# Second feed-forward: the output scaling moved to ACT and POOL, and the gate product moved to POOL

## The chip, the cores and the metric

The kernel runs on one core of one Trainium2 chip. The metric is device time in microseconds of one execution of the whole program, the median of several runs. The engines are named as in the profile: PE (TensorE), DVE (VectorE), ACT (ScalarE), POOL (GpSimd), SP (SyncE, which issues DMAs).

## What is computed

The program is four decoder layers over x of shape (16, 128, 256), each an attention over a context and a feed-forward, with a layer norm ahead of each and a residual sum behind. The change lies in the feed-forward of the second layer, a gated one with emulated fp8 rounding:

```
def _reorder_quantize_x(x, idx):
    scale = jnp.max(jnp.abs(x)) / GLOBAL_DIV
    xr = (x / scale)[:, idx]
    scale_x = jnp.max(jnp.abs(xr), axis=1, keepdims=True) / FP8_MAX
    qx = _fp8(xr / scale_x)
    return (qx, scale_x, scale)
...
g = _qlinear(qx, sx, sc, w_gate, up_reorder_index, out_idx=down_reorder_index)
u = _qlinear(qx, sx, sc, w_up, up_reorder_index, out_idx=down_reorder_index)
t = jax.nn.silu(g) * u
qt, st, sct = _reorder_quantize_x(t, down_reorder_index)
y = _qlinear(qt, st, sct, w_down, down_reorder_index)
...
x = x + _L1_ffn_ref(_layernorm(x, axis=-1), ...)
```

The hidden width is 704, the model width 256.

## The kernel before

The residual X stays on the chip as 16 tiles of 128 rows by 256 columns. The program is a row of stages (`phases`), each a block in which every engine has its own instruction stream, written out in full and run strictly in order; engines meet through semaphores (`wait_ge`, `then_inc`), and a stage ends for all before the next begins. The order of work on an engine is therefore the order of the Python code. `layer1_ffn` is the stage of the change. It takes the 16 tiles one after the other in a software pipeline over i; on each engine some steps are for tile i and others for a tile ahead or behind.

One tile k goes through these steps (line numbers are those of the kernel before):

- Statistics for tile k: DVE bn_stats, bn_aggr and a sum (L544 to L548), then POOL's inverse root (L562, `root_pool`), three tiles ahead.
- `rows_in`: DVE normalises the row tile (L1706), takes the row's absolute maximum (L1708), scales it (L1710) and inverts it (L1712), two tiles ahead. ACT `scaled` divides by it (L1867).
- Rounding of the row tile to the fp8 grid, also two tiles ahead: DVE fold and spread of 256 columns (L1662, L1665) make a magic number, POOL adds it and subtracts it again (L1677, L1681, `rounded`).
- PE turns the tile (L1810), ACT copies it to SBUF (L1883), PE makes gate and up, 704 columns each (L1820).
- `gate_up`: DVE scales gate into G_ (L1725) and up into U_ (L1729), from PSUM. There is one buffer of each. ACT applies silu to G_ in place (L1887).
- `product`: DVE multiplies G_ and U_ into U_ (L1734), takes the absolute maximum (L1736), scales (L1738) and inverts it (L1740). ACT divides U_ by it into VH (L1893, `grown`).
- Rounding of the hidden row: DVE fold and spread of 704 columns (L1662, L1665, `hidden_round`), POOL add and subtract of 704 columns (L1685, L1689, `hidden`).
- PE turns it (L1829), ACT copies it (L1899, L1900), PE multiplies by the down weights (L1838).
- `result`, two tiles behind: DVE scales the output from PSUM into YD by the row's scale and the column scales `ws["d"]` (L1754), and adds it to X (L1756).

The order within iteration i on DVE is: statistics of i+3, gate_up(i), rows_in(i+2), product(i), rows_round(i+2), result(i-2), hidden_round(i). On POOL it is: root of i+3, rounded(i+2), hidden(i).

Of the kernel before, what the change touches and what calls it, by code (L numbers as in the profile page):

```python
# [9 lines left out]
ALU = mybir.AluOpType  # L10
ACT = mybir.ActivationFunctionType
# [3 lines left out]
TILES = 16  # L15
D = 256
# [144 lines left out]
def build(nc, ins, out, xrows, yrows):  # L161
    ctx = ExitStack()
    with ctx:
# [5 lines left out]
        def sems(prefix, names):  # L169
            made = {n: scope[-1].enter_context(nc.semaphore(prefix + "_" + n)) for n in names.split()}  # L170
            owned.extend(made.values())
            return made
# [7 lines left out]
        X = sb("X", [P, TILES, D])  # L180
# [4 lines left out]
        xn = sb("xn", [P, D])  # L185
# [374 lines left out]
        def root_pool(pool, S, k):  # L560
            pool.wait_ge(S["var"], k + 1)
            pool.tensor_tensor(RS[:, k:k + 1], VR[:, k:k + 1], mhalf[:, :], ALU.pow).then_inc(S["rstd"], 1)  # L562
# [1073 lines left out]
        def layer1_ffn():  # L1636

            S = sems("f1", "bn mv var rstd xn rsm vr rq mr rx xq xqT xqTs bc bcs qT qTs gu sg su sil u hsm vh hm hx tq tT tTs o y xo warm")  # L1640
            W = Down1(Arena(AFTER_A1))
            A = Arena(W.end)
            qT = {n: A.take(KC * FF1 // 2).bitcast(BF16).rearrange("p (c n) -> p c n", c=KC) for n in "gu"}
# [7 lines left out]
            VH, MH = A.take(FF1), A.take(FF1)  # L1651
            TQ = A.take(FF1 // 2).bitcast(BF16)
            tqT = A.take(FC1 * P // 2).bitcast(BF16).rearrange("p (c s) -> p c s", c=FC1)
            YD = A.take(D)
            SM = A.take(4 * TILES).rearrange("p (t a) -> p t a", a=4)
            assert A.at <= AFTER_A1
            psb = ps[:, :, :].rearrange("p b n -> p (b n)").bitcast(BF16)
# [9 lines left out]
            with nc.Block() as block:  # L1667
# [4 lines left out]
                @block.gpsimd  # L1672
                def _(pool):
                    def rounded(k):
                        u = k % 2
                        pool.wait_ge(S["mr"], 2 * k + 2)
                        pool.tensor_tensor(VX[:, u, :], VX[:, u, :], MX[:, u, :], ALU.add).then_inc(S["rx"], 1)  # L1677
                        if k >= 2:
                            pool.wait_ge(S["xqT"], k - 1)
                        pool.wait_ge(S["rx"], k + 1)  # L1680
                        pool.tensor_tensor(XQ[:, u, :], VX[:, u, :], MX[:, u, :], ALU.subtract).then_inc(S["xq"], 1)  # L1681

                    def hidden(k):
                        pool.wait_ge(S["hm"], 2 * k + 2)
                        pool.tensor_tensor(VH, VH, MH, ALU.add).then_inc(S["hx"], 1)  # L1685
                        if k:
                            pool.wait_ge(S["tT"], k)
                        pool.wait_ge(S["hx"], k + 1)
                        pool.tensor_tensor(TQ, VH, MH, ALU.subtract).then_inc(S["tq"], 1)  # L1689

                    for i in range(-3, TILES):
                        if i + 3 < TILES:
                            root_pool(pool, S, i + 3)
                        if 0 <= i + 2 < TILES:
                            rounded(i + 2)
                        if i >= 0:
                            hidden(i)

                @block.vector
                def _(dve):  # L1700
                    def rows_in(k):
                        u = k % 2
                        dve.wait_ge(S["rstd"], k + 1)
                        if k >= 2:
                            dve.wait_ge(S["vr"], k - 1)
                        dve.tensor_scalar(XN[:, u, :], X[:, k, :], MV[:, k, 0:1], RS[:, k:k + 1], ALU.subtract, ALU.mult).then_inc(S["xn"], 1)  # L1706
                        dve.wait_ge(S["xn"], k + 1)
                        dve.tensor_reduce(SM[:, k, 0:1], XN[:, u, :], AX.X, ALU.max, apply_absolute_value=True).then_inc(S["rsm"], 1)  # L1708
                        dve.wait_ge(S["rsm"], 3 * k + 1)
                        dve.tensor_scalar(SM[:, k, 0:1], SM[:, k, 0:1], 1.0 / FP8_MAX, None, ALU.mult).then_inc(S["rsm"], 1)  # L1710
                        dve.wait_ge(S["rsm"], 3 * k + 2)
                        dve.reciprocal(SM[:, k, 1:2], SM[:, k, 0:1]).then_inc(S["rsm"], 1)  # L1712

                    def rows_round(k):
                        u = k % 2
                        dve.wait_ge(S["vr"], k + 1)
                        if k >= 2:
                            dve.wait_ge(S["xq"], k - 1)
                        fold(dve, S["mr"], MX[:, u, :], VX[:, u, :])
                        dve.wait_ge(S["mr"], 2 * k + 1)  # L1720
                        spread(dve, S["mr"], MX[:, u, :])

                    def gate_up(k):
                        dve.wait_ge(S["gu"], 2 * k + 1)
                        dve.scalar_tensor_tensor(G_, flat[:, 0:FF1], SM[:, k, 0:1], ws["g"], ALU.mult, ALU.mult).then_inc(S["sg"], 1)  # L1725
                        dve.wait_ge(S["gu"], 2 * k + 2)
                        if k:
                            dve.wait_ge(S["vh"], k)
                        dve.scalar_tensor_tensor(U_, flat[:, 1024:1024 + FF1], SM[:, k, 0:1], ws["u"], ALU.mult, ALU.mult).then_inc(S["su"], 1)  # L1729

                    def product(k):
                        dve.wait_ge(S["sil"], k + 1)
                        dve.wait_ge(S["su"], k + 1)
                        dve.tensor_tensor(U_, G_, U_, ALU.mult).then_inc(S["u"], 1)  # L1734
                        dve.wait_ge(S["u"], k + 1)
                        dve.tensor_reduce(SM[:, k, 2:3], U_, AX.X, ALU.max, apply_absolute_value=True).then_inc(S["hsm"], 1)  # L1736
                        dve.wait_ge(S["hsm"], 3 * k + 1)
                        dve.tensor_scalar(SM[:, k, 2:3], SM[:, k, 2:3], 1.0 / FP8_MAX, None, ALU.mult).then_inc(S["hsm"], 1)  # L1738
                        dve.wait_ge(S["hsm"], 3 * k + 2)
                        dve.reciprocal(SM[:, k, 3:4], SM[:, k, 2:3]).then_inc(S["hsm"], 1)  # L1740

                    def hidden_round(k):
                        dve.wait_ge(S["vh"], k + 1)
                        if k:
                            dve.wait_ge(S["tq"], k)
                        fold(dve, S["hm"], MH, VH)
                        dve.wait_ge(S["hm"], 2 * k + 1)
                        spread(dve, S["hm"], MH)

                    def result(k):  # L1750
                        dve.wait_ge(S["o"], k + 1)
                        if k:
                            dve.wait_ge(S["xo"], k)
                        dve.scalar_tensor_tensor(YD, ps[:, 7, 0:D], SM[:, k, 2:3], ws["d"], ALU.mult, ALU.mult).then_inc(S["y"], 1)  # L1754
                        dve.wait_ge(S["y"], k + 1)
                        dve.tensor_tensor(X[:, k, :], X[:, k, :], YD, ALU.add).then_inc(S["xo"], 1)  # L1756

                    for i in range(-3, TILES + 2):
                        if 0 <= i + 3 < TILES:
                            stats_dve(dve, S, i + 3, 1.0)  # L1760
                        if i == 0:
                            dve.wait_ge(S["bcs"], 3)
                        if 0 <= i < TILES:
                            gate_up(i)
                        if 0 <= i + 2 < TILES:
                            rows_in(i + 2)
                        if 0 <= i < TILES:
                            product(i)
                        if 0 <= i + 2 < TILES:
                            rows_round(i + 2)  # L1770
                        if i >= 2:
                            result(i - 2)
                        if 0 <= i < TILES:
                            hidden_round(i)
                    dve.wait_ge(S["xo"], TILES)

                @block.tensor
                def _(pe):
# [77 lines left out]
                def _(act):  # L1856
# [38 lines left out]
                    def hidden(k):  # L1895
# [3 lines left out]
                        act.activation(tqT[:, 0:FC1 - 1, :], psb[:, 5120:5120 + (FC1 - 1) * P].rearrange("p (c s) -> p c s", s=P), ACT.Copy).then_inc(S["tTs"], 1)  # L1899
                        act.activation(tqT[0:FL1, FC1 - 1, :], psb[0:FL1, 5120 + (FC1 - 1) * P:5120 + FC1 * P], ACT.Copy).then_inc(S["tTs"], 1)  # L1900

                    scaled(0)
                    weights(0)
                    scaled(1)
# [3 lines left out]
                    for i in range(TILES + 1):  # L1908
                        if i + 1 < TILES:
                            rows_in(i + 1)  # L1910
                        if i < TILES:
                            gate(i)
                        if i + 2 < TILES:
                            scaled(i + 2)
                        if i < TILES:
                            grown(i)
                        if i >= 1:
                            hidden(i - 1)


        GT = 4
# [908 lines left out]
```

## Time and profile before

| | before |
|---|---|
| median of 3 runs | 2102.13 us (2090.48 to 2104.6) |
| profiled execution | 2093.78 us |
| its span in the profile | 2092.0 us |
| mean granted PE clock | 0.895 |
| PE busy | 1789.1 us (86%) |
| DVE busy | 1206.1 us (58%) |
| ACT busy | 840.9 us (40%) |
| POOL busy | 829.2 us (40%) |

The span is the time from the first to the last instruction of one profiled execution; 1.8 us lie around it. The busy shares are means over eight stages with different limits, so what a change in one stage is worth has to be read inside that stage.

### The profile page before, as it was taken

What the parts mean: (1) busy time and instruction counts of PE and PEld (TensorE: products, weight loads), DVE (VectorE), ACT (ScalarE), POOL (GpSimd) and SP (SyncE); (2) the same over time, 40 slices, a digit from 0 to 9 for tenths busy, and PEclk for the clock granted to TensorE, in tenths of its full rate; (3) what the DMA queues carried; (4) which work ended last, traced back from release to release, by engine and by line L of the source; (5) the groups of instructions that cost most, each with busy time, mean ns of one, the idle gap of its engine ahead of it and who ended that gap; (6) DMA issues with size and microseconds to landing.
All of it is one profiled execution on the core that took longest, in us unless ns stands there. A gap on an engine that the chain in (4) does not pass through costs nothing. (4 is left out here: it accounts for less than half of the span.)

```text
span 2092.0 us, 32803 instructions
## 1 busy us (share of the span) xinstructions
PE 1789.1 (86%) x11917; PEld 1197.1 (57%) x11917; DVE 1206.1 (58%) x2483; ACT 840.9 (40%) x3221; POOL 829.2 (40%) x808
## 2 busy tenths in 40 slices
PE   5997999995799995556999999997899889995695
PEld 4663333333777773223888888885454456664572
DVE  5776999993166657992344444444552335555434
ACT  4773544542256653331444444443101046561340
POOL 4662456652064444551444554441000023331445
PEclk8999999996699996555999999996999979995797
DMA  5000000004110000004000000001000000004354
GB/s 227 2 1 1 0 1 0 1 0 113 43 31 2 1 1 1 0 0 151 2 2 2 2 2 2 2 2 62 0 0 1 12 14 1 1 1 175 94 134 131
DMA packets 20339, 63.69 MB, mean 30 GB/s; under 512 B 4148, under 2 KB 12540, under 8 KB 17844
## 3 DMA queue, kind: packets, MB, share of 16 engines
q1 hardware_dynamic: 15812, 49.66, 6.7%
q0 software_dynamic: 4368, 11.93, 2.3%
q8 instruction: 97, 1.59, 0.3%
q14 instruction: 62, 0.51, 0.1%
HBM read 51.21 MB, written 10.35 MB: 29 GB/s over the span
## 5 line engine op out<-in xcount | busy, mean ns | idle before, releaser
L573 ACT ACTIVATE prb<-ps,nmx 128x128 f32<-128x128 f32 x1024 | 361.9, 383 | 127.5 <-DVE nmx L532 127.2
L567 POOL TENSOR_TENSOR prb<-prb,rden 128x512 f32<-128x512 f32 x256 | 265.4, 1042 | 332.7 <-DVE rden L537 332.6
L573 ACT ACTIVATION_READ_ACCUMULATOR prb<-ps,nmx 128x1 f32 x1024 | 227.1, 222 | 0.0
L1442 POOL TENSOR_TENSOR arena<-arena 128x256 f32<-128x256 f32 x192 | 135.3, 730 | 182.1 <-DVE arena L1466 182.1
L541 DVE COPY prT<-ps 128x512 f32<-128x512 f32 x192 | 130.4, 679 | 114.8 <-PE ps L587 113.4
L532 DVE TENSOR_REDUCE nmx<-ps 128x4 f32<-128x512 f32 x256 | 169.7, 679 | 5.2 <-PE ps L1181 3.9
L562 POOL TENSOR_TENSOR RS<-VR,mhalf 128x1 f32<-128x1 f32 x96 | 81.5, 849 | 182.5 <-DVE VR L548 182.4
L587 PE MATMUL ps<-C,prb 128*128 128x128 f32 x768 | 124.0, 285 | 23.7 <-POOL prb L567 13.1
L851 PE MATMUL ps<-arena 128*128 128x512 f32 x256 | 128.7, 626 | 9.1 <-ACT arena L892 9.1
L859 PE MATMUL ps<-arena 128*128 128x512 f32 x256 | 128.5, 628 | 0.0
L2188 PE MATMUL ps<-arena 128*128 128x512 f32 x256 | 121.3, 619 | 4.7 <-DVE arena L2325 4.3
L1192 PE MATMUL ps<-arena,cT 128*128 128x256 f32 x512 | 124.0, 386 | 0.0
L1465 DVE TENSOR_TENSOR arena<-ps,arena 128x512 f32<-128x512 f32 x96 | 66.0, 687 | 95.0 <-PE ps L1548 73.1
L587 PEld LDWEIGHTS ps<-C,prb 128*128 128x128 f32 x768 | 87.2, 144 | 55.3 <-POOL prb L567 35.6
L1192 PEld LDWEIGHTS ps<-arena,cT 128*128 128x128 f32 x512 | 92.3, 190 | 26.4 <-issue 16.4
L544 DVE BATCH_NORM_STATS2 ST<-X 128x6 f32<-128x256 f32 x96 | 40.1, 418 | 111.2 <-PEq L1122 55.0
L1548 PE MATMUL ps<-xnT,arena 128*128 128x128 f32 x768 | 93.2, 276 | 0.5 <-ACT xnT L1494 0.5
L1548 PE MATMUL ps<-arena 128*128 128x128 f32 x768 | 93.2, 276 | 0.0
L1548 PEld LDWEIGHTS ps<-xnT,arena 128*128 128x128 f32 x768 | 89.3, 192 | 2.4 <-ACT xnT L1494 0.7
L1548 PEld LDWEIGHTS ps<-arena 128*128 128x128 f32 x768 | 89.4, 192 | 1.5 <-issue 0.2
L2378 POOL MEMSET arena<- 128x1536 f32 x1 | 1.4, 1383 | 223.6 <-POOLq L2134 223.6
L2188 PEld LDWEIGHTS ps<-arena 128*128 128x128 f32 x256 | 50.2, 199 | 57.0 <-issue 50.0
(359 smaller groups left out, 3703.7 us busy)
## 6 DMA issues: line engine op xcount, KB each, us to landing
y_rows<-prb SPq DMA_DIRECT2D x47, 128.0 KB, 1.8
arena<-in_ctx_pairs SPq DMA_DIRECT2D x4, 1024.0 KB, 7.9
arena<-in_w3gu SPq DMA_DIRECT2D x1, 4096.0 KB, 13.3
X<-in_x SPq DMA_DIRECT2D x1, 2048.0 KB, 8.7
arena<-in_w0r SPq DMA_DIRECT2D x1, 2048.0 KB
arena<-in_w0e SPq DMA_DIRECT2D x1, 2048.0 KB
arena<-in_w1o SPq DMA_DIRECT2D x1, 2048.0 KB, 13.2
arena<-in_w1q SPq DMA_DIRECT2D x1, 2048.0 KB, 23.1
```

What stands on the lines that cost most here:

```text
L532: dve.tensor_reduce(nmx[:, heads(b)], four(b), AX.X, ALU.max, negate=True).then_inc(S["mx"], 1)
L541: dve.tensor_copy(prT[:, heads(g % 4), :], four(4)).then_inc(S["prTs"], 1)
L562: pool.tensor_tensor(RS[:, k:k + 1], VR[:, k:k + 1], mhalf[:, :], ALU.pow).then_inc(S["rstd"], 1)
L567: pool.tensor_tensor(PR[k % 2][:, heads(b), :], PR[k % 2][:, heads(b), :], cols(rden[:, heads(b)], P), ALU.mult).then_inc(S["nrm"], 1)
L573: t = act.activation(PR[k % 2][:, h, :], ps[:, b, (h % 4) * P:(h % 4 + 1) * P], ACT.Exp, bias=nmx[:, h:h + 1], accum_out=sums[:, h:h + 1])
L587: t = pe.transpose(ps[:, 4, h * P:(h + 1) * P], PR[k % 2][:, 4 * b + h, :], ident)
L851: pe.matmul(ps[:, q, :], XT4[:, k % 4, c, :], rw[:, (c * 4 + q) * 512:(c * 4 + q + 1) * 512], start=(c == 0), stop=False)
L859: t = pe.matmul(ps[:, 4 + n % 3, :], XT4[:, k % 4, c, :], ew[:, (c * 4 + q) * 512:(c * 4 + q + 1) * 512], start=(c == 0), stop=(c == KC - 1))
L1192: t = pe.matmul(ps[:, bank, 0:D], cT[:, c * P:(c + 1) * P], w[:, c * D:(c + 1) * D], start=(c == 0), stop=(c == 7))
L1442: pool.tensor_tensor(qr[:, u, f, :, :], qc[:, u, f, :, :], qs[:, u, 1 - f, :, :], ALU.add).then_inc(S["qs"], 1)
L1548: t = pe.matmul(ps[:, 4 + g % 2, (2 * f + k) * P:(2 * f + k + 1) * P], af[:, o:o + P], XN[p % 2][:, c, :], start=(c == 0), stop=(c == KC - 1))
L2188: t = pe.matmul(ps[:, z + j, :], wt[:, c * 1024 + f:c * 1024 + f + P], x[c], start=(c == 0), stop=(c == KC - 1))
```

## The change

The multiplication of silu(gate) by up, on DVE before, is done by POOL, between its root and its rounding of the row tile; DVE keeps the maximum, and its gate scaling now waits until the former tile's product is done. The output of the down product is copied from PSUM by ACT with the row's scale (`result` on ACT, after the silu of tile i), into one of two YD buffers; POOL multiplies it by the column scales and adds it to X (`result` on POOL, last in its iteration). DVE's `result` is gone. A new semaphore `yw` stands between POOL's two steps, and POOL waits for the last sum.

```diff
@@ -1637,7 +1637,7 @@
 
 
 
-            S = sems("f1", "bn mv var rstd xn rsm vr rq mr rx xq xqT xqTs bc bcs qT qTs gu sg su sil u hsm vh hm hx tq tT tTs o y xo warm")
+            S = sems("f1", "bn mv var rstd xn rsm vr rq mr rx xq xqT xqTs bc bcs qT qTs gu sg su sil u hsm vh hm hx tq tT tTs o y yw yd xo warm")
             W = Down1(Arena(AFTER_A1))
             A = Arena(W.end)
             qT = {n: A.take(KC * FF1 // 2).bitcast(BF16).rearrange("p (c n) -> p c n", c=KC) for n in "gu"}
@@ -1651,7 +1651,7 @@
             VH, MH = A.take(FF1), A.take(FF1)
             TQ = A.take(FF1 // 2).bitcast(BF16)
             tqT = A.take(FC1 * P // 2).bitcast(BF16).rearrange("p (c s) -> p c s", c=FC1)
-            YD = A.take(D)
+            YD = [A.take(D) for _ in range(2)]
             SM = A.take(4 * TILES).rearrange("p (t a) -> p t a", a=4)
             assert A.at <= AFTER_A1
             psb = ps[:, :, :].rearrange("p b n -> p (b n)").bitcast(BF16)
@@ -1688,13 +1688,29 @@
                         pool.wait_ge(S["hx"], k + 1)
                         pool.tensor_tensor(TQ, VH, MH, ALU.subtract).then_inc(S["tq"], 1)
 
-                    for i in range(-3, TILES):
-                        if i + 3 < TILES:
+                    def product(k):
+                        pool.wait_ge(S["su"], k + 1)
+                        pool.wait_ge(S["sil"], k + 1)
+                        pool.tensor_tensor(U_, G_, U_, ALU.mult).then_inc(S["u"], 1)
+
+                    def result(k):
+                        pool.wait_ge(S["y"], k + 1)
+                        pool.tensor_tensor(YD[k % 2], YD[k % 2], ws["d"], ALU.mult).then_inc(S["yw"], 1)
+                        pool.wait_ge(S["yw"], k + 1)
+                        pool.tensor_tensor(X[:, k, :], X[:, k, :], YD[k % 2], ALU.add).then_inc(S["xo"], 1)
+
+                    for i in range(-3, TILES + 2):
+                        if 0 <= i + 3 < TILES:
                             root_pool(pool, S, i + 3)
+                        if 0 <= i < TILES:
+                            product(i)
                         if 0 <= i + 2 < TILES:
                             rounded(i + 2)
-                        if i >= 0:
+                        if 0 <= i < TILES:
                             hidden(i)
+                        if i >= 2:
+                            result(i - 2)
+                    pool.wait_ge(S["xo"], TILES)
 
                 @block.vector
                 def _(dve):
@@ -1722,6 +1738,8 @@
 
                     def gate_up(k):
                         dve.wait_ge(S["gu"], 2 * k + 1)
+                        if k:
+                            dve.wait_ge(S["u"], k)
                         dve.scalar_tensor_tensor(G_, flat[:, 0:FF1], SM[:, k, 0:1], ws["g"], ALU.mult, ALU.mult).then_inc(S["sg"], 1)
                         dve.wait_ge(S["gu"], 2 * k + 2)
                         if k:
@@ -1729,9 +1747,6 @@
                         dve.scalar_tensor_tensor(U_, flat[:, 1024:1024 + FF1], SM[:, k, 0:1], ws["u"], ALU.mult, ALU.mult).then_inc(S["su"], 1)
 
                     def product(k):
-                        dve.wait_ge(S["sil"], k + 1)
-                        dve.wait_ge(S["su"], k + 1)
-                        dve.tensor_tensor(U_, G_, U_, ALU.mult).then_inc(S["u"], 1)
                         dve.wait_ge(S["u"], k + 1)
                         dve.tensor_reduce(SM[:, k, 2:3], U_, AX.X, ALU.max, apply_absolute_value=True).then_inc(S["hsm"], 1)
                         dve.wait_ge(S["hsm"], 3 * k + 1)
@@ -1747,15 +1762,7 @@
                         dve.wait_ge(S["hm"], 2 * k + 1)
                         spread(dve, S["hm"], MH)
 
-                    def result(k):
-                        dve.wait_ge(S["o"], k + 1)
-                        if k:
-                            dve.wait_ge(S["xo"], k)
-                        dve.scalar_tensor_tensor(YD, ps[:, 7, 0:D], SM[:, k, 2:3], ws["d"], ALU.mult, ALU.mult).then_inc(S["y"], 1)
-                        dve.wait_ge(S["y"], k + 1)
-                        dve.tensor_tensor(X[:, k, :], X[:, k, :], YD, ALU.add).then_inc(S["xo"], 1)
-
-                    for i in range(-3, TILES + 2):
+                    for i in range(-3, TILES):
                         if 0 <= i + 3 < TILES:
                             stats_dve(dve, S, i + 3, 1.0)
                         if i == 0:
@@ -1768,11 +1775,9 @@
                             product(i)
                         if 0 <= i + 2 < TILES:
                             rows_round(i + 2)
-                        if i >= 2:
-                            result(i - 2)
                         if 0 <= i < TILES:
                             hidden_round(i)
-                    dve.wait_ge(S["xo"], TILES)
+                    dve.wait_ge(S["vh"], TILES)
 
                 @block.tensor
                 def _(pe):
@@ -1899,6 +1904,12 @@
                         act.activation(tqT[:, 0:FC1 - 1, :], psb[:, 5120:5120 + (FC1 - 1) * P].rearrange("p (c s) -> p c s", s=P), ACT.Copy).then_inc(S["tTs"], 1)
                         act.activation(tqT[0:FL1, FC1 - 1, :], psb[0:FL1, 5120 + (FC1 - 1) * P:5120 + FC1 * P], ACT.Copy).then_inc(S["tTs"], 1)
 
+                    def result(k):
+                        act.wait_ge(S["o"], k + 1)
+                        if k >= 2:
+                            act.wait_ge(S["xo"], k - 1)
+                        act.activation(YD[k % 2], ps[:, 7, 0:D], ACT.Copy, scale=SM[:, k, 2:3]).then_inc(S["y"], 1)
+
                     scaled(0)
                     weights(0)
                     scaled(1)
@@ -1910,12 +1921,16 @@
                             rows_in(i + 1)
                         if i < TILES:
                             gate(i)
+                        if i >= 2:
+                            result(i - 2)
                         if i + 2 < TILES:
                             scaled(i + 2)
                         if i < TILES:
                             grown(i)
                         if i >= 1:
                             hidden(i - 1)
+                    result(TILES - 1)
+
 
 
         GT = 4
```

On POOL, in the middle of the stage, one tile before the change is this (a row is an instruction: its line, what it writes and reads, and the semaphores it waits for; `f1_mr` and `f1_hm` are raised by DVE's folds and spreads, `f1_rx` and `f1_hx` by POOL itself, `f1_tT` and `f1_xqT` by PE):

```order
L562 TENSOR_TENSOR RS<-VR,mhalf 128x1 [waits f1_var]
L1677 TENSOR_TENSOR arena<-arena 128x256 [waits f1_mr]
L1681 TENSOR_TENSOR arena<-arena 128x256 [waits f1_rx,f1_xqT]
L1685 TENSOR_TENSOR arena<-arena 128x704 [waits f1_hm]
L1689 TENSOR_TENSOR arena<-arena 128x704 [waits f1_hx,f1_tT]
L562 TENSOR_TENSOR RS<-VR,mhalf 128x1 [waits f1_var]
```

And this is one tile of the changed kernel, whose line numbers are its own:

```order
L562 TENSOR_TENSOR RS<-VR,mhalf 128x1 [waits f1_var]
L1694 TENSOR_TENSOR arena<-arena 128x704 [waits f1_sil,f1_su]
L1677 TENSOR_TENSOR arena<-arena 128x256 [waits f1_mr]
L1681 TENSOR_TENSOR arena<-arena 128x256 [waits f1_rx,f1_xqT]
L1685 TENSOR_TENSOR arena<-arena 128x704 [waits f1_hm]
L1689 TENSOR_TENSOR arena<-arena 128x704 [waits f1_hx,f1_tT]
L1698 TENSOR_TENSOR arena<-arena 128x256 [waits f1_y]
L1700 TENSOR_TENSOR X<-X,arena 128x256 [waits f1_yw]
L562 TENSOR_TENSOR RS<-VR,mhalf 128x1 [waits f1_var]
```

The product L1694 now stands ahead of both roundings, and the result's two instructions behind them.

On DVE, from the last step of `rows_in` to the next gate scaling, before:

```order
L1712 RECIPROCAL arena<-arena 128x1 [waits f1_rsm]
L1734 TENSOR_TENSOR arena<-arena 128x704 [waits f1_su,f1_sil]
L1736 TENSOR_REDUCE arena<-arena 128x1 [waits f1_u]
L1738 TENSOR_SCALAR arena<-arena 128x1 [waits f1_hsm]
L1740 RECIPROCAL arena<-arena 128x1 [waits f1_hsm]
L1662 TENSOR_SCALAR arena<-arena 128x256 [waits f1_xq,f1_vr]
L1665 TENSOR_SCALAR arena<-arena 128x256 [waits f1_mr]
L1754 SCALAR_TENSOR_TENSOR arena<-ps,arena 128x256 [waits f1_xo,f1_o]
L1756 TENSOR_TENSOR X<-X,arena 128x256 [waits f1_y]
L1662 TENSOR_SCALAR arena<-arena 128x704 [waits f1_tq,f1_vh]
L1665 TENSOR_SCALAR arena<-arena 128x704 [waits f1_hm]
```

The same stretch of the changed kernel (L1751 is the maximum, L1743 the gate scaling):

```order
L1728 RECIPROCAL arena<-arena 128x1 [waits f1_rsm]
L1751 TENSOR_REDUCE arena<-arena 128x1 [waits f1_u]
L1753 TENSOR_SCALAR arena<-arena 128x1 [waits f1_hsm]
L1755 RECIPROCAL arena<-arena 128x1 [waits f1_hsm]
L1662 TENSOR_SCALAR arena<-arena 128x256 [waits f1_xq,f1_vr]
L1665 TENSOR_SCALAR arena<-arena 128x256 [waits f1_mr]
L1662 TENSOR_SCALAR arena<-arena 128x704 [waits f1_tq,f1_vh]
L1665 TENSOR_SCALAR arena<-arena 128x704 [waits f1_hm]
L544 BN_STATS ST<-X 128x6
L546 BN_AGGR MV<-ST 128x2 [waits f1_bn]
L548 TENSOR_SCALAR VR<-MV 128x1 [waits f1_mv]
L1743 SCALAR_TENSOR_TENSOR arena<-ps,arena 128x704 [waits f1_u,f1_gu]
```

The maximum now waits (`f1_u`) for an instruction of POOL, and three instructions of DVE are gone.

## Rows read from the trace of the kernel before

**Rows 1.** The page, part 1: busy us, share, instructions by engine.

```profile
PE 1789.1 (86%) x11917; PEld 1197.1 (57%) x11917; DVE 1206.1 (58%) x2483; ACT 840.9 (40%) x3221; POOL 829.2 (40%) x808
```

**Rows 2.** Tile 0 in order of time: start us, us, engine, line, operation.

```profile
803.01 0.95 DVE L1725 SCALAR_TENSOR_TENSOR arena<-ps,arena 128x704 f32<-128x704 f32 x1 [3.54 <-PE ps L1820]
...
804.60 0.78 ACT L1887 ACTIVATE arena<-arena 128x704 f32<-128x704 f32 x1
...
804.97 0.41 DVE L1706 TENSOR_SCALAR arena<-X,MV,RS 128x256 f32<-128x256 f32 x1
```

**Rows 3.** The stage's end, in order of time.

```profile
951.86 1.67 POOL L1689 TENSOR_TENSOR arena<-arena 128x704 bf16<-128x704 f32 x1
...
953.59 0.96 PE L1829 MATMUL ps<-arena 128*128 128x128 bf16 x6 [2.17 <-POOL arena L1689]
...
957.11 0.48 DVE L1754 SCALAR_TENSOR_TENSOR arena<-ps,arena 128x256 f32<-128x256 f32 x1 [3.30 <-PE ps L1838]
957.62 0.42 DVE L1756 TENSOR_TENSOR X<-X,arena 128x256 f32<-128x256 f32 x1
958.54 0.48 SPq L1366 DMA_DIRECT2D prb<-in_w2qr  x1
```

**Rows 4.** Seven tiles: span, then busy of PE, PEld, DVE, ACT, POOL; clock.

```profile
840.69:909.50 68.81, 35.58 (x154) 17.94 (x154) 66.17 (x135) 23.19 (x43) 37.51 (x36) 0.57 0.00 1
```

**Rows 5.** DVE in order of time, one tile of the middle.

```profile
881.72 1.35 DVE L1706 TENSOR_SCALAR arena<-X,MV,RS 128x256 f32<-128x256 f32 x1
...
883.83 0.89 DVE L1734 TENSOR_TENSOR arena<-arena 128x704 f32<-128x704 f32 x1
884.75 0.89 DVE L1736 TENSOR_REDUCE arena<-arena 128x1 f32<-128x704 f32 x1
...
886.48 0.48 DVE L1754 SCALAR_TENSOR_TENSOR arena<-ps,arena 128x256 f32<-128x256 f32 x1
...
887.57 1.05 DVE L1662 TENSOR_SCALAR arena<-arena 128x704 int32<-128x704 int32 x1
```

**Rows 6.** POOL in order of time, the same tile; idle time in brackets.

```profile
879.43 1.67 POOL L1685 TENSOR_TENSOR arena<-arena 128x704 f32<-128x704 f32 x1 [1.02 <-DVE arena L1665]
881.24 1.67 POOL L1689 TENSOR_TENSOR arena<-arena 128x704 bf16<-128x704 f32 x1
882.88 0.60 POOL L562 TENSOR_TENSOR RS<-VR,mhalf 128x1 f32<-128x1 f32 x1
886.64 0.73 POOL L1677 TENSOR_TENSOR arena<-arena 128x256 f32<-128x256 f32 x1 [3.16 <-DVE arena L1665]
887.51 0.72 POOL L1681 TENSOR_TENSOR arena<-arena 128x256 bf16<-128x256 f32 x1
889.26 1.67 POOL L1685 TENSOR_TENSOR arena<-arena 128x704 f32<-128x704 f32 x1 [1.02 <-DVE arena L1665]
```

**Rows 7.** Groups by line and shape: count, busy us, mean ns.

```profile
L567 POOL TENSOR_TENSOR prb<-prb,rden 128x512 f32<-128x512 f32 x256 | 265.4, 1042 | 332.7 <-DVE rden L537 332.6
...
L579 ACT ACTIVATE xnT<-ps 128x256 f32<-128x256 f32 x48 | 18.5, 384 | 48.8 <-PE ps L595 48.8
...
L1053 POOL TENSOR_TENSOR arena<-arena 128x512 f32<-128x512 f32 x8 | 10.2, 1271 | 0.0
```

**Rows 8.** DVE and POOL in order of time, tile 1.

```profile
816.42 0.89 DVE L1736 TENSOR_REDUCE arena<-arena 128x1 f32<-128x704 f32 x1
...
818.30 0.72 POOL L1677 TENSOR_TENSOR arena<-arena 128x256 f32<-128x256 f32 x1 [3.17 <-DVE arena L1665]
...
819.18 0.82 POOL L1681 TENSOR_TENSOR arena<-arena 128x256 bf16<-128x256 f32 x1
...
820.45 1.67 POOL L1685 TENSOR_TENSOR arena<-arena 128x704 f32<-128x704 f32 x1 [0.46 <-DVE arena L1665]
```

**Rows 9.** DVE and POOL in order of time, tile 14.

```profile
940.04 0.89 DVE L1736 TENSOR_REDUCE arena<-arena 128x1 f32<-128x704 f32 x1
...
943.71 1.68 POOL L1685 TENSOR_TENSOR arena<-arena 128x704 f32<-128x704 f32 x1 [2.18 <-DVE arena L1665]
```

## Prediction

> **What bounds the kernel now.** I read the busy shares first, to see that no engine bounds the whole program: PE is busy for 86% of the span, DVE for 58, POOL for 40, over eight stages of different kinds [rows 1]. So I went to the stage that the diff touches, the second feed-forward. Its first tile's gate scaling starts at 803.0 us [rows 2], its last output sum ends at 957.62 + 0.42 = 958.04 us, and the next stage's first DMA is issued only at 958.54 us [rows 3]. Nothing of the next stage overlaps it, so a microsecond gained or lost here is gained or lost at the program's end.
>
> Inside it the sums by stretch name the bound: from 840.69 to 909.50 us lie seven tiles, 68.81 us, 9.83 each, and in them DVE is busy for 66.17 us, POOL for 37.51, PE for 35.58, ACT for 23.19 [rows 4]. One tile of DVE in order of time confirms it: its instructions stand end to end, with no idle time noted before any of them [rows 5]. On POOL the same tile leaves 1.02 and 3.16 us idle, both until DVE's L1665 [rows 6]. Some of DVE's time is waiting for the SBUF port that it shares with POOL: the normalisation L1706 takes 1.35 us with POOL's L1689 under way, and 0.41 without [rows 2, 5]; the fold L1662 of 704 columns takes 1.05 in rows 5.
>
> **What the change takes from DVE.** Per tile: the product L1734, 883.83 to 884.75, 0.92 us; and the result's L1754 and L1756, 886.48 to 887.57, 1.09 us [rows 5]. Together 2.01 of 9.83. If DVE stayed the bound, a tile would take 7.82 us.
>
> **What it gives to ACT.** One 128x256 copy from PSUM with a scale. The nearest row is the same shape from PSUM, 0.38 us [rows 7]; ACT idles far over half of the stage (23.19 busy in 68.81). It stands ahead of the scaling of a later row tile, whose input is ready long before the chain below needs it. I take 0.40 us, and nothing on the path except once, at the end.
>
> **What it gives to POOL.** A product of 704 columns, and a multiply and an add of 256. No row shows a POOL multiply of two full operands. The nearest are the two-operand add and subtract of the same widths: 1.67 us for 704 (L1685, L1689), 0.73 for 256 (L1677, L1681) [rows 6]. From below there is L567, a 128x512 multiply whose second operand is one number spread over 128 columns: 1.042 us, against 1.271 for a full add of 512 [rows 7], or 0.82 of it. I take the full-operand rows, 1.67 and 0.73, since the new operands are full; 0.82 of them is the lower end. From above the bound is a port wait, priced below. POOL's work per tile becomes 3 x 1.67 + 4 x 0.73 + 0.60 (the root L562) = 8.53 us.
>
> **Why POOL's waits don't hide.** 8.53 is under 9.83, but POOL works strictly in order, and two of its waits now lie behind its own new product. The round of one tile on POOL is: product; then DVE's maximum, scale, reciprocal and the fold and spread of the row tile; then POOL's rounding of the row tile; then DVE's fold and spread of the 704 hidden columns; then POOL's rounding of these; then result, root, and the next product. Before, DVE made the product while POOL rounded or idled. Step by step, start to start:
> (a) product to DVE's maximum: 1.67, and 0.05 for the hand-over, as L1689 ended at 951.86 + 1.67 = 953.53 and its taker started at 953.59 [rows 3]: 1.72.
> (b) maximum to the row rounding: 816.42 to 818.30, 1.88 [rows 8].
> (c) row rounding to hidden rounding: 818.30 to 820.45, 2.15 [rows 8]. I take tile 1 and not the later ones (886.64 to 889.26, 2.62 [rows 6]), as in tile 1 DVE had no result yet between its folds, and after the change it never has.
> (d) hidden rounding to what follows: 879.43 to 882.88, 3.45 [rows 6].
> (e) result, two dependent instructions of 256: L1677 to L1681, 886.64 to 887.51, is 0.87 [rows 6], and 0.73 - 0.03 for the second: 1.57.
> (f) root: 0.60 - 0.03 = 0.57, the 0.03 since an independent POOL instruction starts that much before the former's end (881.24 + 1.67 against 882.88 [rows 6]).
> Sum 11.34 us a tile. DVE's own 7.82 lies beside it, with 3.5 us of slack; the port waits that DVE now suffers go into that slack. The new waits cost DVE nothing else: behind its maximum, which waits for POOL's product, stand both folds, and they are in (b) and (c). The new wait of the gate scaling for the former product is met before DVE gets there. PE's instructions keep their order, and its inputs come from the same steps.
>
> **The whole stage, as a walk.** Product 0 waits for the silu: 804.60 + 0.78 + 0.08 = 805.46 us [rows 2] (0.08 for a hand-over, a little above that in (a)). Tiles 0 and 1 have no result: 9.77 each, product 2 starts at 825.00. Ten full tiles: 113.4, product 12 at 938.40. Two without root, 10.77 each: product 14 at 959.94. Tile 14 has no row rounding either: 1.72, then from maximum to hidden rounding 940.04 to 943.71, 3.67 [rows 9] (ACT waited for POOL in that stretch, so it is a little too much), then 3.45 and 1.57: 10.41, product 15 at 970.35. Its hidden rounding starts 1.72 + 3.67 later, at 975.74, and ends 1.81 + 1.67 later, at 979.22. From that end to the output's first instruction it is 953.53 to 957.11, 3.58 [rows 3]: 982.80. ACT 0.40 and hand-over 0.08, then 0.87 + 0.73 on POOL: **984.9 us against 958.0, so +26.8 us** (the sum rounded last).
>
> The profiled execution took 2093.8 us, which gives 2120.6. It lies near the low end of the runs shown (2090.5 to 2104.6); their median is 2102.1, and since a measurement compares medians I add there: **2129 us**, 1.3% slower. About 1% (21 us) is what a measurement here can tell from no change.
>
> **Rivals.**
> 1. *Cheaper multiplies.* If POOL's multiply costs 0.82 of an add for full operands too, the product is 1.37 and the result's multiply 0.60: 0.43 less a tile, 6.9 us in all, +19.9, 2122 us, within 1%. For it: L567's row. Against: its second operand hardly moves through memory. 15%.
> 2. *Port waits fall on POOL.* L1706 (0.41 us without POOL) now comes due during POOL's second hidden subtraction, as before [rows 5, 6], and what starts next on POOL is the result's multiply. If DVE, having waited, then shuts POOL out for its whole 0.41, thirteen tiles lose 5.3 us: +32, 2134 us. Before, it cost POOL next to nothing: L1706 ended at 881.72 + 1.35 = 883.07 while L562 ran from 882.88 in its usual 0.60 [rows 5, 6]. But L562 has one column, and L1681 took 0.82 instead of 0.73 in tile 1 beside a fold [rows 8]. 13%. The Trainium skill (SBUF — State Buffer, Who interferes with whom) has this as a rule: of a VectorE instruction with two SBUF inputs or in a two-port mode and a GpSimd instruction, whichever starts first holds the shared pair for the whole instruction and the other fully blocks. The DVE side agrees with L1706's 1.35; by the rule alone rival 2 would be the forecast, at 2134.
> 3. *DVE stays the bound, and it gets faster.* POOL's round trips to DVE hide behind its other work, and the tile falls to POOL's own 8.53: 16 x 1.30 = 21 us less, 2081 us. It decides at 9.83 - 8.53 = 1.30 us of POOL waits a tile; (a) to (f) hold 11.34 - 8.53 = 2.81. Of these 1.88 in (b) alone are DVE instructions whose input is the product, and the only POOL work that could fill them stands behind them in its queue. For it speaks only that POOL's spans are rough. 5%.
>
> The Trainium skill (GPSIMD Engine Reference, Engine selection) speaks against the whole move: elementwise work on a tile belongs on VectorE, GpSimd being about two times slower for two inputs. Here the row is 1.67 against DVE's 0.89 for the same 704 columns [rows 5, 6], so it agrees, but the sum does not rest on it: the loss comes from the order.
>
> **How the numbers follow.** The forecast has 62%, the rivals 15, 13 and 5, and 5% are for what I don't see. The lower end takes in rival 1 on the base of the profiled execution, 2114, and some of rival 3: 2106. The upper end takes rival 2 and the scatter of the runs before, 7 us either way: 2142. Slower by over 1%: nine tenths of the forecast, all of rival 2 and a little of the rest, 0.70. Within 1%: rival 1, the forecast's low edge and half of the unseen, 0.25. Faster by over 1%: rival 3, 0.05.
>
> **What would show it.** In the profile after, the tile's period should be 11.3 us; POOL's idle time a tile should be before the row rounding (about 1.9) and before the hidden rounding (about 0.6), and none before the product; DVE should idle 2 to 4 us ahead of its maximum L1751, ended by POOL's L1694; L1694 should take 1.67 (1.37 for rival 1); L1698 0.73 (over 1.0 for rival 2). The forecast is wrong if POOL idles before its product, if the period is under 10, or if anything outside 790 to 985 us moves.

## The result, and the profile after

| | before | changed |
|---|---|---|
| median of 4 runs | 2096.3 us (2089.1 to 2104.6) | 2121.5 us (2112.7 to 2124.9) |
| ratio to before | | 1.0121, 95% interval 1.0090 to 1.0152 |
| profiled execution | 2093.8 us | 2124.9 us |
| the stage, from ACT's table load to the next stage's first DMA | 790.49 to 958.54: 168.05 us | 796.95 to 988.65: 191.70 us |
| one tile in the middle | 9.83 us | 11.15 us |

The change made the kernel slower by 1.2%, 25 us. Of the 31.1 us between the two profiled executions 23.65 lie in the stage. Another 6.5 lie ahead of it (790.49 against 796.95), in code that is the same in both: they had gathered by the DMA of L1032, issued at 555.61 us before and at 561.84 after. I count them to the scatter of single runs: in the eight kernels below, which share that code too, the stage starts anywhere from 788.65 to 799.79 us. Medians and ratios, here and below, leave out executions that were disturbed and took 2429 us or more: four of the 90 of the eight kernels, and three of the 64 of the kernel before that were timed beside them.

The first view is that of the sums by stretch, over seven tiles (columns as in [rows 4]):

```profile
860.03:938.10 78.07, 36.20 (x156) 18.02 (x155) 54.63 (x113) 25.71 (x49) 58.81 (x57) 0.57 0.00 1
```

78.07 / 7 is 11.15 us a tile. DVE's busy time fell from 66.17 to 54.63, POOL's rose from 37.51 to 58.81, and neither fills the 78.07: no engine is full any more. What does bound the tile stands in the order of time. POOL, one tile, the product L1694 to the next one (answers to [rows 6]):

```profile
853.71 1.67 POOL L1694 TENSOR_TENSOR arena<-arena 128x704 f32<-128x704 f32 x1
857.31 0.72 POOL L1677 TENSOR_TENSOR arena<-arena 128x256 f32<-128x256 f32 x1 [1.93 <-DVE arena L1665]
858.17 0.82 POOL L1681 TENSOR_TENSOR arena<-arena 128x256 bf16<-128x256 f32 x1
859.46 1.67 POOL L1685 TENSOR_TENSOR arena<-arena 128x704 f32<-128x704 f32 x1 [0.47 <-DVE arena L1665]
861.27 1.68 POOL L1689 TENSOR_TENSOR arena<-arena 128x704 bf16<-128x704 f32 x1
862.91 0.69 POOL L1698 TENSOR_TENSOR arena<-arena 128x256 f32<-128x256 f32 x1
863.67 0.72 POOL L1700 TENSOR_TENSOR X<-X,arena 128x256 f32<-128x256 f32 x1
864.35 0.55 POOL L562 TENSOR_TENSOR RS<-VR,mhalf 128x1 f32<-128x1 f32 x1
864.87 1.67 POOL L1694 TENSOR_TENSOR arena<-arena 128x704 f32<-128x704 f32 x1
```

POOL idles twice, both times for DVE: 1.93 us ahead of the row rounding and 0.47 ahead of the hidden rounding. Ahead of its product it does not idle, in this tile or in any but the first, where it waits for the silu. DVE in the same part of a tile (answers to [rows 5]):

```profile
872.92 1.33 DVE L1722 TENSOR_SCALAR arena<-X,MV,RS 128x256 f32<-128x256 f32 x1
...
877.72 0.89 DVE L1751 TENSOR_REDUCE arena<-arena 128x1 f32<-128x704 f32 x1 [2.63 <-POOL arena L1694]
...
879.94 0.78 DVE L1662 TENSOR_SCALAR arena<-arena 128x704 int32<-128x704 int32 x1 [0.41 <-ACT arena L1898]
880.75 0.93 DVE L1665 TENSOR_SCALAR arena<-arena 128x704 f32<-128x704 f32 x1
```

DVE now idles 2.63 us a tile until POOL's product. So the two engines wait for each other in turn, and the round trip is the tile. ACT has one step in it: ahead of the fold of the hidden row DVE idles 0.41 us until ACT has divided that row (L1898), and POOL's 0.47 us come behind that. The view of the waits, over the stage, says the same in sums (who waited for whom: us in total, times, longest):

```profile
DVE arena L1751 <- POOL arena L1694: 43.3, 16, 4.9
...
POOL arena L1677 <- DVE arena L1665: 30.8, 16, 2.9
...
POOL arena L1685 <- DVE arena L1665: 13.3, 16, 3.4
```

The normalisation (L1722 here, L1706 before) still takes 1.33, waiting for the port, but in time that DVE has to spare. The end (answers to [rows 3]):

```profile
969.04 0.95 DVE L1743 SCALAR_TENSOR_TENSOR arena<-ps,arena 128x704 f32<-128x704 f32 x1
969.20 1.68 POOL L1685 TENSOR_TENSOR arena<-arena 128x704 f32<-128x704 f32 x1 [3.42 <-DVE arena L1665]
...
971.03 1.66 POOL L1689 TENSOR_TENSOR arena<-arena 128x704 bf16<-128x704 f32 x1
972.65 0.64 POOL L1698 TENSOR_TENSOR arena<-arena 128x256 f32<-128x256 f32 x1
...
974.04 1.66 POOL L1694 TENSOR_TENSOR arena<-arena 128x704 f32<-128x704 f32 x1
...
986.73 0.64 POOL L1698 TENSOR_TENSOR arena<-arena 128x256 f32<-128x256 f32 x1 [1.34 <-ACT arena L1911]
987.44 0.72 POOL L1700 TENSOR_TENSOR X<-X,arena 128x256 f32<-128x256 f32 x1
988.65 0.47 SPq L1366 DMA_DIRECT2D prb<-in_w2qr  x1
```

and the last product before:

```profile
945.46 0.89 DVE L1734 TENSOR_TENSOR arena<-arena 128x704 f32<-128x704 f32 x1
```

From the last gate scaling to the next stage it is 19.61 us, before 14.99 (943.55 to 958.54), 4.62 more. Most of that is POOL's queue again: from the gate scaling to the last product it is 5.00 us (969.04 to 974.04), since the hidden rounding of tile 14 and the result of tile 12 stand ahead of it, where before it was 1.91 (943.55 to 945.46). The slower product adds 0.8 and the output's way over ACT and POOL instead of DVE 1.0, while the stretch from the maximum to the hidden rounding is 0.3 shorter.

### The profile page after: what moved, and what is told of

The parts are those of the page before. It is cut to its first block and busy times, and to the rows that moved or that the text cites. A ratio compares the mean times of both kernels' runs of the same rounds, so it can differ in the third digit from the quotient of the medians.

```text
span 2123.1 us, 32836 instructions
## 1 busy us (share of the span) xinstructions
PE 1794.6 (85%) x11917; PEld 1201.5 (57%) x11917; DVE 1177.5 (55%) x2435; ACT 845.6 (40%) x3237; POOL 875.7 (41%) x856
## 5 line engine op out<-in xcount | busy, mean ns | idle before, releaser
L1548 PEld LDWEIGHTS ps<-arena 128*128 128x128 f32 x768 | 89.4, 192 | 1.5 <-issue 0.2
L1843 PE MATMUL ps<-arena 128*128 128x256 bf16 x96 | 25.1, 411 | 74.6 <-ACT arena L1905 74.6
```

Source lines behind the costliest of these rows:

```text
L1548: t = pe.matmul(ps[:, 4 + g % 2, (2 * f + k) * P:(2 * f + k + 1) * P], af[:, o:o + P], XN[p % 2][:, c, :], start=(c == 0), stop=(c == KC - 1))
```

## Experiments

Eight kernels, each timed in 12 executions (the last in 6) beside the kernel before on the same chip. Ratios are to that kernel. The tile and the stage are from each one's profile, the stage measured as in the table above; they are much sharper than the ratio, whose interval is 0.2 to 0.4% wide to each side. Each comes from one execution, but kernels that end alike have the same last column within 0.02 us, and every stage's difference to before lies inside the interval of its ratio.

| kernel | ratio (95%) | tile, us | stage, us | last gate to end, us |
|---|---|---|---|---|
| before | 1 | 9.83 | 168.05 | 14.99 |
| the change | 1.0121 (1.0090 to 1.0152) | 11.15 | 191.70 | 19.61 |
| result_only | 0.9999 (0.9979 to 1.0019) | 9.77 | 169.08 | 16.26 |
| product_only | 1.0038 (1.0014 to 1.0063) | 10.23 | 178.39 | 17.39 |
| result_in_gap | 1.0017 (0.9995 to 1.0040) | 9.78 | 173.96 | 18.23 |
| result_root_in_gap | 0.9992 (0.9971 to 1.0014) | 9.28 | 167.84 | 18.23 |
| before_rows_first | 0.9975 (0.9949 to 1.0002) | 9.07 | 158.27 | 14.99 |
| result_only_rows_first | 0.9959 (0.9936 to 0.9983) | 9.01 | 158.31 | 16.26 |
| result_only_gated | 0.9965 (0.9942 to 0.9987) | 8.75 | 156.47 | 16.28 |
| after_rows_first | 1.0114 (1.0074 to 1.0155) | 11.20 | 192.35 | 19.61 |

### The two halves

**result_only**: the change without POOL's product; DVE makes it as before.

```diff
-                        if 0 <= i < TILES:
-                            product(i)
...
-                        if k:
-                            dve.wait_ge(S["u"], k)
...
+                        dve.wait_ge(S["sil"], k + 1)
+                        dve.wait_ge(S["su"], k + 1)
+                        dve.tensor_tensor(U_, G_, U_, ALU.mult).then_inc(S["u"], 1)
```

> Half of the change alone: the output goes through ACT and POOL, the product stays on DVE. Theory (POOL's order and the port set the tile): DVE loses 1.09 us of a tile's 9.83, but its row normalisation still ends only with POOL's second hidden subtraction, and behind it stand the maximum of the row tile, the product, the hidden maximum and the folds: 3.64 + 0.76 + 0.92 + 1.89 + 2.15 = 9.36 us a tile, 6 to 8 us less than before in all, ratio about 0.9965. Rival (only DVE's amount of work counts): 9.83 - 1.09 = 8.74 us a tile, 17 us less, ratio about 0.992. If the output through ACT and POOL were itself the loss of the change, slower than before.

Measured: 9.77 us a tile, ratio 0.9999. Both theories were wrong, the first by 0.4 us a tile. It left out a second port wait, which DVE in order of time shows:

```profile
884.60 1.35 DVE L1715 TENSOR_SCALAR arena<-X,MV,RS 128x256 f32<-128x256 f32 x1
...
886.70 1.29 DVE L1743 TENSOR_TENSOR arena<-arena 128x704 f32<-128x704 f32 x1
```

and POOL beside it:

```profile
885.76 0.68 POOL L1693 TENSOR_TENSOR arena<-arena 128x256 f32<-128x256 f32 x1
886.52 0.72 POOL L1695 TENSOR_TENSOR X<-X,arena 128x256 f32<-128x256 f32 x1
```

DVE's product takes 1.29 instead of 0.89; it starts while POOL adds the result to X (886.52 to 887.24). DVE was relieved of 1.09 us a tile, and the tile is 0.06 shorter. The product's wait took 0.40 of the difference. Another 0.41 is idle time: with no result between its folds DVE reaches the fold of the hidden row before ACT has divided that row.

```profile
880.48 0.78 DVE L1662 TENSOR_SCALAR arena<-arena 128x704 int32<-128x704 int32 x1 [0.41 <-ACT arena L1892]
```

The two hidden folds wait 0.13 us more for POOL in sum (0.78 + 0.93 against 1.05 + 0.53). The stage is 1.0 us longer than before: from the last gate scaling on it takes 1.3 us more (16.26 against 14.99), which uses up what the full tiles gained.

**product_only**: the kernel before with the product on POOL, and the result on DVE.

```diff
+                        if i >= 0:
+                            product(i)
...
+                        if k:
+                            dve.wait_ge(S["u"], k)
...
-                        dve.wait_ge(S["sil"], k + 1)
-                        dve.wait_ge(S["su"], k + 1)
-                        dve.tensor_tensor(U_, G_, U_, ALU.mult).then_inc(S["u"], 1)
```

> The other half alone: POOL makes the product, DVE keeps the output. Theory (round trips between POOL and DVE): 1.72 + 1.88 + 2.62 + 3.45 + 0.57 = 10.24 us a tile, 6 to 9 us more than before, ratio about 1.0035. Rival (work alone): POOL's own work is 7.07 us a tile and DVE's 8.9, so it would be about 15 us faster than before, ratio 0.993.

Measured: 10.23 a tile, ratio 1.0038, as the round trips gave (10.24); the stage, 10.3 us longer than before, is a little over the 6 to 9 forecast. POOL is far from full here and the kernel is still slower than before. So the product's move alone costs 0.40 a tile. The result's move, which left the tile as it was with the product on DVE, adds 0.92 once the round trip is the tile (11.15 - 10.23): 1.44 for its two instructions on POOL, less 0.47 by which DVE's stretch between the roundings is shorter (2.62 to 2.15), and 0.05 on the root.

### Is it the amount of POOL's work, or its order?

**result_in_gap** and **result_root_in_gap**: the change, with POOL's steps in another order; no instruction is added or taken away. The diff is of the first; in the second the root of tile i + 3 stands behind the result, too, and no longer ahead of the product.

```diff
                         if 0 <= i < TILES:
                             product(i)
+                        if i >= 2:
+                            result(i - 2)
                         if 0 <= i + 2 < TILES:
                             rounded(i + 2)
                         if 0 <= i < TILES:
                             hidden(i)
-                        if i >= 2:
-                            result(i - 2)
```

> The change with one move: on POOL the result's two instructions stand between the product and the rounding of the row tile, where POOL idled for 1.92 us a tile. Theory (the order loses the time): the 1.4 us of the result vanish in that idle time, 11.15 - 1.41 = 9.74 us a tile; about 22 us less than the change, within 3 us of the kernel before, ratio 0.998 to 1.002. Rival (POOL's added work or its port use loses it): no more than a few us less than the change, ratio 1.008 or over.

> The same with the root of the tile three ahead moved into the idle time too. Theory: another 0.5 us a tile goes, 9.2 to 9.3 us a tile, 7 to 10 us less than the kernel before, ratio about 0.996. Rival (the idle time is shorter than it looks, or the maximum waits for what now stands ahead of the rounding): no gain over the kernel with only the result moved.

Measured: 9.78 and 9.28 us a tile. POOL of result_root_in_gap in order of time:

```profile
884.19 1.73 POOL L1694 TENSOR_TENSOR arena<-arena 128x704 f32<-128x704 f32 x1
885.88 0.64 POOL L1698 TENSOR_TENSOR arena<-arena 128x256 f32<-128x256 f32 x1
886.59 0.72 POOL L1700 TENSOR_TENSOR X<-X,arena 128x256 f32<-128x256 f32 x1
887.27 0.60 POOL L562 TENSOR_TENSOR RS<-VR,mhalf 128x1 f32<-128x1 f32 x1
887.87 0.72 POOL L1677 TENSOR_TENSOR arena<-arena 128x256 f32<-128x256 f32 x1
```

The idle 1.93 us is filled, and the tile is shorter by as much (11.15 - 9.28 = 1.87). The same work in another order is 24 us faster in the stage (191.70 to 167.84), which is then as long as before: the change's loss is its order and not the amount of POOL's work. With only the result moved the stage is 17.7 us shorter than in the change, where about 22 were forecast. The forecast for both moves, 7 to 10 us less than the kernel before, did not come: the stage is 0.2 us shorter. Up to tile 13 it gains 6.1 us, but the two last steps from gate scaling to gate scaling take 17.77 us against 15.13, and from the last one on it is 18.23 against 14.99: there POOL's hidden rounding of the tile before still stands ahead of the product, and the output still goes the longer way.

### The port

**before_rows_first**: the kernel before, with one step of DVE moved.

```diff
                     for i in range(-3, TILES + 2):
+                        if i >= 0 and i + 2 < TILES:
+                            rows_in(i + 2)
                         if 0 <= i + 3 < TILES:
                             stats_dve(dve, S, i + 3, 1.0)
...
-                        if 0 <= i + 2 < TILES:
+                        if i < 0 and 0 <= i + 2 < TILES:
                             rows_in(i + 2)
```

**after_rows_first** is the same move in the changed kernel.

> The kernel before, with one move: DVE normalises the row tile two ahead (and takes its maximum) at the head of its iteration, ahead of the statistics, at a time when POOL has not yet begun the hidden rounding. Theory (the normalisation's 1.35 us are 0.41 of work and 0.94 of waiting for the port that POOL's second hidden subtraction holds): the wait goes, 9.83 - 0.94 = 8.89 us a tile, 12 to 14 us less in all, ratio 0.993 to 0.995. Rival (the 0.94 us are the instruction's own, or another instruction inherits the wait): 9.83 stays, ratio 1.000.

> The change with the row normalisation moved to the head of DVE's iteration and nothing else. Theory (POOL's order and round trips set the tile, DVE has slack): the port wait of 0.94 us goes and is worth nothing, 11.1 us a tile as in the change, ratio to before about 1.011. Rival (the port waits of DVE set the tile there too): 10.2 us a tile, ratio 1.005.

Measured: 9.07 instead of 9.83 in the one, 11.20 instead of 11.15 in the other. In before_rows_first the normalisation takes 0.41 us (the median of 16):

```profile
880.44 0.41 DVE L1706 TENSOR_SCALAR arena<-X,MV,RS 128x256 f32<-128x256 f32 x1
...
883.19 0.94 DVE L1729 SCALAR_TENSOR_TENSOR arena<-ps,arena 128x704 f32<-128x704 f32 x1
884.24 0.89 DVE L1734 TENSOR_TENSOR arena<-arena 128x704 f32<-128x704 f32 x1
```

so 0.94 of its 1.35 was waiting, and 0.76 of that became gain. The rest is the step behind L1729. In the kernel before the normalisation started 0.85 us after it (880.87 to 881.72); the product, which reads what L1729 writes, starts 1.05 after it. That is not a wait for POOL: the step is 1.05 in tile 13 too, where POOL's subtraction runs on and the wait lies inside the product's own time.

```profile
918.71 0.94 DVE L1729 SCALAR_TENSOR_TENSOR arena<-ps,arena 128x704 f32<-128x704 f32 x1
918.78 1.68 POOL L1689 TENSOR_TENSOR arena<-arena 128x704 bf16<-128x704 f32 x1
...
919.76 1.45 DVE L1734 TENSOR_TENSOR arena<-arena 128x704 f32<-128x704 f32 x1
```

The stage is 9.8 us shorter, not 12 to 14, and the ratio, 0.9975, is above the 0.993 to 0.995 forecast. In after_rows_first the normalisation takes 0.40 too, and DVE only idles longer for the product:

```profile
884.70 0.40 DVE L1722 TENSOR_SCALAR arena<-X,MV,RS 128x256 f32<-128x256 f32 x1
...
892.01 0.89 DVE L1751 TENSOR_REDUCE arena<-arena 128x1 f32<-128x704 f32 x1 [3.61 <-POOL arena L1694]
```

2.63 became 3.61 us. (The tile is 0.05 longer because POOL's hidden addition now takes 1.77 instead of 1.67 and its result's multiply 0.64 instead of 0.69.) The same 0.94 us is worth 0.76 where DVE is the bound and nothing where the round trip is: this pair shows most directly that the bound moved. The ratio of before_rows_first alone would not have told it from 1.

**result_only_rows_first** and **result_only_gated** put both lessons into result_only; in the second POOL's result also moves ahead of its row rounding and waits for DVE's product.

```diff
...
+                        if i >= 2:
+                            if i < TILES:
+                                pool.wait_ge(S["u"], i + 1)
+                            result(i - 2)
                         if 0 <= i + 2 < TILES:
                             rounded(i + 2)
                         if 0 <= i < TILES:
                             hidden(i)
-                        if i >= 2:
-                            result(i - 2)
...
```

> The output through ACT and POOL, product on DVE, and the same move of the row normalisation. Theory (port): the product on DVE now comes due while POOL multiplies and adds the result, and waits until that ends, so the wait that left the normalisation comes back there; about 3.45 + 1.45 + 0.8 for the product + 1.89 + 2.15 = 9.7 less what the product overlaps, 9.3 to 9.7 us a tile, ratio 0.996 to 1.000. Rival (work alone): 9.77 - 0.94 = 8.83 us a tile, ratio 0.993.

> As the kernel before this one, but POOL's result waits until DVE's product of the same iteration is done, and so runs beside the hidden maximum, which has one SBUF input and didn't wait for POOL in any row. Theory (port): neither normalisation nor product waits any more, at most the fold of the row tile waits for 0.3 us; 8.7 to 9.0 us a tile, ratio 0.992 to 0.995. Rival (POOL's result costs DVE time wherever it stands): no gain over the ungated kernel.

Measured: 9.01 for the first, between the two theories. There DVE and POOL hold each other up: DVE's product at 886.87 takes 1.30, and POOL's sum takes 1.25 instead of 0.72. The forecast of 9.3 to 9.7 had the product wait for both of POOL's result instructions; it waited for the multiply alone (0.41), and the sum then waited for it (0.53):

```profile
887.50 1.25 POOL L1695 TENSOR_TENSOR X<-X,arena 128x256 f32<-128x256 f32 x1
```

The gated one takes 8.75 a tile and 156.47 us for the stage, 11.6 less than before and 35.2 less than the change. Its tile is as forecast; its ratio, 0.9965, is a little above the 0.992 to 0.995 forecast and does not differ from the ungated one's. Both ratios are below 1 with their whole interval.

## Why the prediction was right, and which of its steps missed

The direction, the range (2106 to 2142), the size (+26.8 us forecast, ratio 1.0121 or +25.4 measured) and the mechanism held: the round trip through POOL's queue became the tile. That the total came so near is in part luck, as the stage itself gave 23.65. Of the 2129 us forecast, most of the distance to 2121 is the base: with four runs the median before is 2096.3, not 2102.1.

- **DVE's relief** was right as work, wrong as worth. "If DVE stayed the bound, a tile would take 7.82 us" is not borne out: in result_only 1.09 us taken from DVE brought 0.06 a tile, as port waits (0.53) and a wait for ACT (0.41) took nearly all of its place. The forecast did not rest on it.
- **Price of POOL's instructions**: L1694 took 1.67 as taken. The result's multiply took 0.63 to 0.70, not 0.73. Rival 1 fell in its larger part: the wide multiply is no cheaper than an add. In its smaller part it was near: 0.63 alone, against its 0.60.
- **The round trip**, (a) to (f): forecast 1.72, 1.88, 2.15, 3.45, 1.57, 0.57; after, from the rows above, (c) 857.31 to 859.46 is 2.15, (d) 859.46 to 862.91 is 3.45, (e) 862.91 to 864.35 is 1.44, (f) 864.35 to 864.87 is 0.52, and (a) and (b) together are 853.71 to 857.31, 3.60 of 3.60. The sum was 0.19 too high, nearly all of it in (e) and (f). In (e) the multiply was shorter, and the sum started 0.07 after it and not 0.14. In (f) the root took 0.55; the 0.60 that the text calls usual is its time right behind a waiting normalisation, as before_rows_first shows, where the normalisation has moved and the root takes 0.55.
- **The walk**: +26.8 forecast, +23.65 measured in the stage. The 0.19 of ten full tiles is 1.9 of the 3.1 us, and the two without root give 0.4. Tile 14 took 9.92 from product to product (964.12 to 974.04) instead of 10.41. The 3.67 in it, which the text had called a little too much, was 3.39, and it stands in tile 15 as well.
- **Rival 2** (port waits fall on POOL): the instruction that follows the normalisation, L1698, took 0.69 where the normalisation came due and 0.63 where it did not (the last tiles), 0.06 and not 0.41. The rule of the Trainium skill (SBUF — State Buffer, Who interferes with whom), that the first to start holds the pair for its whole instruction, fits DVE's waits here but for their last 0.3 us: L1722 ends at 885.40, 0.14 after POOL's L1689 (883.58 + 1.68), though it needs 0.41 alone. As a price for POOL's next instruction 0.41 was far too much. Behind a DVE product of 704 columns POOL did lose 0.53 in result_only_rows_first, and in the kernel before its L1689 at 939.20 had taken 2.34 instead of 1.67, with tile 14's L1734 under way from 939.12.
- **Rival 3** (DVE stays the bound) fell: POOL waits 1.93 + 0.47 us a tile, over the 1.30 from which it would have decided.
- **ACT's part**: the copy took 0.46 to 0.47, not 0.40, and cost nothing on the path except once, at the end, as said.
- **A sign of being wrong** that the prediction named did show: something outside 790 to 985 us moved, 6.5 us ahead of the stage. The code there is the same, and the starts of the stage in the other kernels scatter as widely; what made these 6.5 us is not shown.

What stays open: whether the 1.8 us by which result_only_gated's stage is shorter than its ungated sibling's show in the total time; the ratios' intervals are too wide to tell the two apart.

## What to carry to other kernels

Before work goes to an idle engine, write out where in that engine's queue it stands, and who waits for it there: the same POOL work was worth +24 us at the queue's end and nothing in the idle gap. Two engines that hand a tile to and fro are bound by the round trip, though both look idle for a quarter of the time or more. Look at instructions that take longer in the stage than elsewhere: on DVE beside POOL these are port waits, and moving one step to a moment when POOL waits gained more here than moving work off the engine.

## What the runs showed of the hardware

- DVE's two-input products and its tensor-scalar steps of 256 and 704 columns took longer while a POOL instruction ran (in middle tiles 0.41 became 1.35 and 0.89 became 1.29 us), and the wait lies inside the instruction's recorded time, not ahead of it. DVE's maximum of 704 columns took 0.89 in all kernels, and its scalings of 704 columns from PSUM 0.93 to 0.95, whatever POOL did.
- It goes both ways: with a DVE instruction in front of it, POOL's sum of 256 columns took 1.25 us instead of 0.72, its hidden addition 1.77 instead of 1.67 (after_rows_first, 884.85 us), and its root 1.20 instead of 0.55 (result_only, 887.20 us, beside DVE's product).
- POOL's multiply of 256 columns took 0.63 to 0.64 us undisturbed, its add 0.72; of 704 columns both took 1.66 to 1.69 undisturbed.
